# A causal mask added by a matmul instead of VectorE, and spline coefficients loaded one block later

## The edit

Two edits. The product of the new keys gets a second matmul, the identity (bf16) times `later` (bf16), accumulated in the same PSUM region; VectorE's add is gone. The coefficients `cd` have a new place, in the buffer `WK`, which `ffn1` uses up to its end; so their load stands behind the wait for the end of `ffn1` and behind the load of the bias. The area `side`, which follows it, stays at its place.

```diff
                             product(pe, dst[:, 0:S], [(q, kT[:, g, :])])
-                            product(pe, dst[:, S:SK], [(q, kTn[:, b % 2, g, :])]).then_inc(act_ring.sem_filled, 1)
+                            product(pe, dst[:, S:SK], [(q, kTn[:, b % 2, g, :]), (identb[0:T, 0:T], later)]
+                                    ).then_inc(act_ring.sem_filled, 1)
...
                             act_ring.wait_filled(dve, b, f"s{j}")
-                            new_keys = act_ring.bank[f"s{j}"][0:T, S:SK]
-                            link(dve.tensor_tensor(new_keys, new_keys, later, ALU.add))
                             link(dve.tensor_reduce(mx[:, k:k + 1], act_ring.bank[f"s{j}"][0:T, 0:SK], AX, ALU.max,
                                                    negate=True))
...
-            cd = Area(R0, 18432).get(16 * 3 * P, dt=BF16, rows=84, k=16, s=3, q=P)
-            side = Area(WK, 10240).get(2 * 4 * P, dt=BF16, i=2, t=4, q=P)
+            A = Area(WK, 7168)
+            cd = A.get(16 * 3 * P, dt=BF16, rows=84, k=16, s=3, q=P)
+            side = A.get(2 * 4 * P, dt=BF16, i=2, t=4, q=P)
...
                 stages[3]["sync"](sp)
                 x_ready(sp, 3)
-                spline["load"](sp)
                 stages[4]["load"](sp)
...
                 if n == 4:
                     stages[4]["load_bias"](sp)
+                    spline["load"](sp)
```

## What the kernel has to compute

```python
# L1 attention: 16 heads of 128, 4 kv heads; T = 375 context keys ahead of the 112 new ones
k_full = jnp.concatenate([k_ctx, k], axis=1)
causal = jnp.where(j > i, -jnp.inf, 0.0)              # 112 x 112, new keys only
mask = jnp.concatenate([jnp.zeros((L, T)), causal], axis=1)
scores = jnp.einsum('blhd,bmhd->bhlm', q, k_full) * scale + mask
probs = jax.nn.softmax(scores, axis=-1)
...
# L3 feed-forward: weights are cubic (Catmull-Rom) curves through control points
gate_w = spline_reconstruct(gate_cp, INTER, HIDDEN)
up_w = spline_reconstruct(up_cp, INTER, HIDDEN)
down_w = spline_reconstruct(down_cp, HIDDEN, INTER)
```

## Where the time went without the edit

| what | value |
|---|---|
| median of 3 runs | 2167.56 us (2166.01 to 2168.83) |
| the profiled execution | 2166.01 us, span 2164.2 us, mean granted clock 0.979 |
| TensorE busy | 2036.5 us, 94% |
| VectorE busy | 1152.8 us, 53% |
| ScalarE busy | 825.2 us, 38% |
| L1743, mask add on VectorE | 128 x 281 ns (median), first 850.4, last 1376.0 us |
| L1744, row maximum on VectorE | 128 x 665 ns (median) |
| idle time of TensorE, 850 to 1376 us, ended by VectorE | 1.9 us, 2 times |
| load of `cd` | 1 DMA, 1008.0 KB, issued at 1392.3 us |
| load of `wkc1` (1024.0 KB), issue to landing | 5.0 us |

### One profiled run, no edit

How to read it: one execution, slowest core, us unless ns; L and a number is a source line. 1 busy time by engine, 2 the same in 40 slices (tenths; PEclk the granted TensorE clock), 3 DMA queues, 4 the chain that set the end, 5 groups by cost and what they waited for, 6 DMA issues and landing times.

```text
span 2164.2 us, 28614 instructions
## 1 busy us (share of the span) xinstructions
PE 2036.5 (94%) x10533; PEld 1156.7 (53%) x10556; DVE 1152.8 (53%) x2597; ACT 825.2 (38%) x1717; POOL 182.0 (8%) x466
## 2 busy tenths in 40 slices
PE   8999999999999798999999999999689888888999
PEld 3444444444666344555555555466444455556665
DVE  1324455258122485675666666578556568864221
ACT  1333223312111264554544554455332245553331
POOL 1011110000000121110111111011000000000000
PEclk9999999999999999999999999999899989998999
DMA  5355342551641421020000001220000322210000
GB/s 232 134 214 202 154 160 92 211 200 53 211 148 64 150 104 47 22 101 22 24 26 23 22 22 44 92 78 21 19 16 13 134 92 85 91 55 6 11 11 15
DMA packets 60315, 185.12 MB, mean 86 GB/s; under 512 B 10578, under 2 KB 29010, under 8 KB 54463
## 3 DMA queue, kind: packets, MB, share of 16 engines
q1 hardware_dynamic: 58451, 145.55, 19.5%
q0 software_dynamic: 1728, 37.75, 4.5%
HBM read 124.61 MB, written 49.50 MB: 80 GB/s over the span
## 4 chain that ended last, share of the span: by engine, by line
PE 82%; DVE 12%; ACT 3%; issue 2%; DMA 1%; SPq 1%; POOL 0%; DVEq 0%; ACTq 0%
PE psum L120 58%; PE psum L113 8%; PE psum L1567 5%; PE psum L2594 5%; PE psum L1611 5%; DVE small L2473 2%; PE psum L1155 1%; PE psum L2402 1%; DVE R L1322 1%; DVE R L1321 1%; DVE WK L2479 1%; DMA R<-in_wkv 1%; DVE small L301 1%; DVE WK L324 1%; DVE WK L1312 0%
## 5 line engine op out<-in xcount | busy, mean ns | idle before, releaser
L120 PE MATMUL psum<-R,WK 128*125 128x512 f32 (+11 forms) x3080 | 1047.0, 486 | 30.9 <-DMA WK<-in_ctxT 7.5
L120 PEld LDWEIGHTS psum<-R,WK 128*112 128x112 f32 (+4 forms) x3094 | 504.1, 171 | 521.2 <-issue 407.8
L113 PE MATMUL psum<-small,WK 112*125 112x112 f32 (+5 forms) x2036 | 280.1, 268 | 65.9 <-DVE WK L1312 20.0
L113 PEld LDWEIGHTS psum<-small,WK 112*125 112x125 f32 (+5 forms) x2036 | 225.6, 155 | 171.7 <-issue 83.7
L120 PE MATMUL psum<-WK,R 128*32 128x128 f32 (+3 forms) x1752 | 201.3, 358 | 4.3 <-ACT WK L2433 1.9
L120 PE MATMUL psum<-R 128*128 128x112 f32 (+4 forms) x832 | 146.8, 326 | 10.5 <-DVE R L1928 9.3
L120 PEld LDWEIGHTS psum<-WK,R 128*32 128x32 f32 (+3 forms) x1752 | 109.7, 137 | 68.4 <-issue 20.7
L120 PEld LDWEIGHTS psum<-R 128*128 128x128 f32 (+2 forms) x832 | 102.8, 182 | 56.5 <-issue 41.4
L1661 ACT ACTIVATE WK<-psum,small 112x487 f32<-112x487 f32 x128 | 96.9, 757 | 76.7 <-DVE small L1746 72.7
L1567 PE MATMUL psum<-R,WK 128*112 128x512 f32 x256 | 120.1, 592 | 0.0
L1743 DVE TENSOR_TENSOR psum<-psum,R 112x112 f32<-112x112 f32 x128 | 35.1, 274 | 152.8 <-PE psum L120 152.8
(11 more groups left out here) (238 smaller groups left out, 2155.8 us busy)
## 6 DMA issues: line engine op xcount, KB each, us to landing
R<-in_wf POOLq DMA_DIRECT2D x6, 4096.0 KB, 13.7
d_w<-R POOLq DMA_DIRECT2D x6, 2048.0 KB, 19.5
R<-d_w SPq DMA_DIRECT2D x6, 2048.0 KB, 10.5
WK<-in_ctxT SPq DMA_DIRECT2D x16, 750.0 KB, 6.6
d_v<-WK SPq DMA_DIRECT2D x16, 750.0 KB
R<-in_wq SPq DMA_DIRECT2D x7, 1024.0 KB, 8.3
R<-in_wo SPq DMA_DIRECT2D x6, 1024.0 KB, 15.8
d_k<-X SPq DMA_DIRECT2D x8, 750.0 KB, 5.2
```

The lines of the kernel that those rows point to most:

```text
L113: ins = pe.transpose(dst, src, idn[0:k, 0:k])
L120: ins = pe.matmul(dst, lhs, rhs, start=k == 0, stop=k == len(pairs) - 1)
```

## Timing with the edit

The edit cost 1.2% of the run time.

| | us |
|---|---|
| before, median of 4 | 2166.78 (2164.93 to 2168.83) |
| after, median of 4 | 2192.57 (2191.88 to 2196.09) |
| ratio after to before | 1.0122, 95% interval 1.0104 to 1.0140 |
| profiled execution after | 2195.5, span 2193.7, mean granted clock 0.974 |

The change makes the kernel 25.8 us slower. Both edits cost time, and about equally.

The account below looks back on a forecast made before the run. The prediction took TensorE to bound the second attention block and the late coefficient load to hold the start of the third. It summed 2167.6 + 11 (mask) + 8 (late load) = 2187 us, range 2177 to 2195.

Parts of the forecast that it names:

- The term of the mask: Second attention block: 128 bf16 mask matmuls put on TensorE, likeliest 90 ns each, +11 us.
- the term of the late load: Start of the third attention block: first spline matmuls wait for the late coefficients, taken as +8 us.
- The VectorE add is not on the path: Second attention block: TensorE sets the pace, so taking 128 adds of 281 ns (36 us) off VectorE gains nothing.
- the strongest argument for a gain: Second attention block: VectorE's round trip paces the loop, 30 us given back, about 2146 us; chance of faster 0.04.
- 50 to 105 ns a matmul, likeliest 90, half of it an exposed weight load: Second attention block: each mask matmul streams about 50 ns and only partly hides the next f32 weight load; +11 us.
- The clock, up to 2 us: Start of the third attention block: the clock, at half by the wait, may take up to 2 us longer to return.
- All held for about 8 us by the late load: Third attention block's start: load issued at about 1565.9 us, 1 MB lands after 5.0 us, all engines held; +8 us.

## Review

### Why the prediction was right, and where its sum was short

The prediction was +19 us, 2187 us with a range to 2195; measured were +25.8 us, 2192.6 us. The direction and both causes held. The term of the mask came out near its size, although it left out a small gain; the term of the late load was too small.

**The main cause, in two halves.** The kernel is slower because the mask went from an engine with slack to the one that paces the block, and because a load that had been hidden now stands in front of TensorE. With the mask moved alone the kernel took 12.4 us more; with the late load alone it took 14.2 us more.

**"The VectorE add is not on the path": right once the pipeline is full, wrong while it fills.** TensorE was busy 150.00 of 150 us in the middle of this block and VectorE 97.66. With the mask left out altogether, neither added nor multiplied, the block from its first output product to its last took the same 514.2 us. But ahead of the first output product the adds are in the chain of waits. From the first score product to there the kernel before took 20.7 us, as did both kernels with the late load alone (in one part and in two); without any mask it took 18.1 us, and with the mask as a bf16 matmul 18.4. The prediction put this at nothing; it is a gain of 2.3 us. It is small beside the 36 us of adds: the strongest argument for a gain, that TensorE's full record hides a loop paced by VectorE, falls, since the kernel without any mask took 2164.12 us against 2165.36.

**"50 to 105 ns a matmul, likeliest 90, half of it an exposed weight load": right.** "Exposed" means that TensorE has to wait for the load, as no running matmul is long enough to hide it. From output product to output product the block grew by 11.8 us for 121 mask matmuls, 98 ns each; with the 2.3 us gained ahead of that the mask cost 9.5 us in the trace, where the prediction had 11, and 12.4 us by the medians (9 to 16). The reason held as well. The chain of waits shows the four f32 transposes behind the scores, which the change does not touch; these lines are of the kernel with the mask matmul alone:

```profile
1015.29 0.39 PE psum L113 x4
1015.67 0.88 PE psum L120 x5
1016.55 0.47 PE psum L113 x4
```

and these of the kernel without any mask:

```profile
1011.95 0.39 PE psum L113 x4
1012.34 0.83 PE psum L120 x4
1013.16 0.42 PE psum L113 x4
```

The bf16 matmul adds 0.05 us to the products (0.83 to 0.88) and 0.05 us to the transposes (0.42 to 0.47). A second bf16 mask matmul behind the first added only 51 ns. The same mask as an f32 product, whose second pass is about twice as long as a bf16 matmul and hides the load, left the transposes at 0.42 us and cost about its stream (0.19 us in the chain, 198 ns by the block). The weight loads of the transposes show the same. The kernel before, and then with the mask matmul alone (timeline: start us, us, engine, line, what):

```profile
1013.58 0.46 PEld L113 LDWEIGHTS psum<-small,WK 112*125 112x125 f32 x4
1013.67 0.59 PE L113 MATMUL psum<-small,WK 112*125 112x112 f32 x4
```

```profile
1016.34 0.21 PE L120 MATMUL psum<-R,small 112*112 112x112 bf16 x1
1016.34 0.46 PEld L113 LDWEIGHTS psum<-small,WK 112*125 112x125 f32 x4
1016.39 0.63 PE L113 MATMUL psum<-small,WK 112*125 112x112 f32 x4
```

The first load starts together with the mask matmul, and the four take 0.46 us in both kernels. So the time is not a pause at the change from bf16 to f32, in which the loads would start late or run slower: the loads keep their pace, about 0.1 us each, and the short matmul covers only half of one. The Trainium skill, "TensorE: Matmul & The Clock Gate", "LDWEIGHTS (loading the stationary operand)", puts a weight load at its columns / 1.2 ns whatever its rows, so by that page 112 to 125 columns take an estimated 93 to 104 ns. For the f32 loads the trace agrees (four transposes in 0.42 us). For a bf16 load of 112 columns the same rule gives 93 ns, but the second bf16 mask matmul cost 51 ns with its load, and there the measurement decides.

**"The clock, up to 2 us": the size held by luck, the place did not.** The prediction looked for the loss right behind the hole. The granted clock did fall in the hole, in which TensorE did nothing, to 0.50, its lower level. But from the first spline matmul to VectorE's first work on the q projection both traces took about the same (10.0 us before, 9.7 after). Before the change TensorE started there at 1.00 and fell to 0.50 for a while behind small waits; over 10 us its mean clock was 0.83 before and 0.64 after, and it was busy 7.96 us before and 8.67 after. So less waiting made up for the slower clock. VectorE's last update of the feed-forward block (0.75 us), for one, had run beside the first spline matmuls and now lay in the hole. What was lost came later. In windows (us, busy us by engine, PEclk, DMA share, GB/s) of the changed kernel:

```profile
1630.00:1650.00 20.00, 17.49 (x69) 9.60 (x68) 13.85 (x37) 5.67 (x12) 1.54 (x4) 0.91 0.07 23
...
1730.00:1750.00 20.00, 16.27 (x64) 8.92 (x65) 9.53 (x23) 4.30 (x9) 1.09 (x2) 0.91 0.00 1
```

and of the same stretches of the kernel before:

```profile
1603.00:1623.00 20.00, 17.15 (x71) 8.82 (x70) 13.81 (x37) 5.57 (x12) 1.54 (x4) 1.00 0.07 21
...
1703.00:1723.00 20.00, 16.47 (x77) 9.11 (x76) 10.44 (x24) 5.73 (x12) 1.67 (x4) 1.00 0.04 9
```

The block behind the hole took 159.4 us against 157.2, with one load put late. Both traces with one late load have the two dips, and no trace with the load in its old place has them. But with the load late and in two parts it took 158.0 us and the clock was 1.00 in both stretches. In the 4 us in which the first dip begins TensorE was busy for 2.14 us, but at the same place in the kernel before it was busy for 2.06 of 4 us and the clock stayed at 1.00. What brings the dips is not shown. So the 2 us that the prediction allowed for the clock were not lost for its reason; that about as much was lost later is luck.

**"All held for about 8 us by the late load": the step that missed, by size.** The path was right: VectorE's last update, then the stores of x, the bias load and `cd` on SyncE, 2.7 us until the issue (the prediction had 2.9). Then it took the landing of 1 MB as 5.0 us, from a load of that size at the very start of the program. Here it landed after 8.60 us, in both traces with one late load, and TensorE stood idle for 11.5 us. By this step the sum was 3.5 us short. The bias load of 224 KB was in flight beside it and took 5.2 us instead of 3.2, so the two did slow each other. But 224 KB are not enough for the whole difference: at the 410 GB/s of the early load they are an estimated 0.6 us. The rate was lower too. In windows of the early load (kernel before) and of the late one (after):

```profile
3.00:4.00 1.00, 0.00 (x0) 0.00 (x0) 0.00 (x0) 0.00 (x0) 0.00 (x0) 1.00 0.98 410
```

```profile
1582.00:1588.00 6.00, 0.00 (x0) 0.00 (x0) 0.00 (x0) 0.00 (x0) 0.00 (x0) 0.63 0.87 219
...
1588.00:1589.00 1.00, 0.00 (x0) 0.00 (x0) 0.00 (x0) 0.00 (x0) 0.00 (x0) 0.50 0.14 49
1589.00:1590.00 1.00, 0.00 (x0) 0.00 (x0) 0.00 (x0) 0.00 (x0) 0.00 (x0) 0.50 0.06 25
```

For six microseconds the DMA engines were nearly as busy as in the early load and moved about half as much, and for the last two almost all of them had finished. The early load has 128 rows of 8,192 bytes, this one 84 rows of 12,288; whether that makes the difference was not tested, and neither was a load of `cd` issued ahead of the bias. With only the first quarter of `cd` waited for, and the rest in flight beside it, the landing took 5.81 us and the hole was 8.7 us. The Trainium skill, "DMA: Bandwidth & Descriptors", "Anatomy of one DMA — SWDGE (gpsimd) path", has for a DMA issued from GpSimd 2.0 us plus bytes at 436 GB/s, an estimated 4.4 us for these 1.03 MB; SyncE's load here took 8.60 us, and the measurement decides.

**What is left of the difference.** The prediction was 6.8 us short: 3.5 us are the landing, 1.4 us the mask by its medians, and the rest, about 2 us, is the size of what the block behind the hole lost in the trace (2.2 us) and lies within the spread between executions.

**A misreading beside the prediction.** The prediction used the f32 transposes and the bf16 rate, and both were read rightly. The expectation for the mask as an f32 product took the 0.83 us of four score matmuls for four products; they are two products of two passes each. So it was off by half: 12 to 13 us were expected and 23.3 measured.

### What to carry to other kernels

Before work is moved between engines, look at the stage: work taken from an engine with slack gains little (here 2.3 us for 36 us of adds, all where the pipeline fills), and work put on the one that is full costs all of its length, plus the load of the next weights as far as a short matmul fails to cover it. In an f32 stream a small bf16 matmul is cheap only if what follows it loads quickly; here about 50 ns of stream cost 98. A load that moves behind the end of the stage ahead costs its whole landing time at the place where the first instruction waits, and that time is to be read from a load in like company; waiting for only the first part got 2.8 us back.

### What was not expected of the hardware

- An f32 product is two matmul records, so the mask product of 112 columns cost 198 ns in f32 and, as the second of two, 51 ns in bf16, while an f32 transpose is one record of about 105 ns (0.42 us for four).
- A load of 1008 KB beside one of 224 KB landed after 8.60 us, moving 219 GB/s for most of it, where one of 1024 KB at the program's start landed after 5.0 us at about 400 GB/s. The cause of the lower rate is open.
- Executions with the late load alone spread over 13.7 us (2174.2 to 2187.8 us), and the two longest had the lowest mean clock, 0.973, against 0.978 to 0.980 for the others.
